# Attention with routed experts on one core: sums of P for two steps in one pair, six visits per group

## The diff under test

The sums of a group stood at ten pairs, one at each; now two stand together at four pairs of a group's walk and one at each of two others. The experts' visits move to pairs without sums. The turning of the outputs moves from pairs 4 and 9 to pairs 3 and 10. Nothing else differs.

```diff
-PV_AT = {0: 8, 1: 9, 3: 0, 5: 1, 6: 2, 8: 3, 10: 4, 12: 5, 14: 6, 16: 7}
-VISIT_AT = {0: (15, 17), 1: (2, 4, 7, 9, 11, 15)}
+PV_AT = {5: (0, 1), 7: (2,), 9: (3, 4), 13: (5, 6), 16: (7,)}
+PV_LATE_AT = {1: (8, 9)}
+LAST_PV_AT = {0: (8,), 1: (9,)}
+VISIT_AT = {0: (14, 17), 1: (3, 6, 8, 11, 14, 17)}
 for _n in range(2, 6):
-    VISIT_AT[_n] = (2, 4, 7, 9, 11, 15, 17)
-VISIT_AT[6] = (2, 4, 7, 9, 11)
-MAX_AT, OUT_AT = 13, {4: 1, 9: 0}
+    VISIT_AT[_n] = (0, 3, 6, 8, 11, 14, 17)
+VISIT_AT[6] = (0, 3, 6, 8, 11)
+MAX_AT, OUT_AT = 13, {3: 1, 10: 0}
...
-        if p in PV_AT and (n if p > 1 else n - 1) in range(NG):
-            w.append(("pv", n if p > 1 else n - 1, PV_AT[p]))
+        late = LAST_PV_AT if n == NG else PV_LATE_AT if n else {}
+        w.extend(("pv", n - 1, s) for s in late.get(p, ()))
+        if n < NG:
+            w.extend(("pv", n, s) for s in PV_AT.get(p, ()))
```

## The program it belongs to

```python
xn = layernorm(x)                                   # x: (2, 1024, 128), float32
q, k, v = xn @ Wq + bq, xn @ Wk + bk, xn @ Wv + bv  # 16 query heads, 4 key/value groups, 8 wide
q, k = rope(q), rope(k)
scores = where(causal, q @ k.T / sqrt(8), -inf)     # per head: 1024 x 1024
attn = softmax(scores) @ v
out_attn = attn @ Wo + bo
topv, topi = top_k(xn @ Wg.T, 2)                    # 8 experts, 2 per token
comb = softmax(topv) placed at topi
h = silu(xn @ W1[e].T + b1[e]) * (xn @ W2[e].T + b2[e])
out_ffn = sum_e comb[:, e] * (h @ W3[e].T + b3[e])
out = x + out_attn + out_ffn
```

## The kernel as it stood

| | |
|---|---|
| median of three runs | 394.41 us (393.36 to 395.66) |
| the profiled execution's own time | 391.29 us |
| its span | 389.5 us |
| TensorE matmul busy | 291.5 us (75%), 2297 instructions |
| VectorE busy | 299.6 us (77%) |
| ScalarE busy | 218.7 us (56%) |
| GpSimd busy | 179.7 us (46%) |
| granted TensorE clock, mean | 0.873 of full |
| chain that ended last | PE 49%, DVE 14%, SPq 12%, ACT 10% |

### Profiler output for the unedited kernel

One profiled execution on the slowest core, in us unless ns is written; L12 is line 12 of the kernel. 1 busy time (PEld: TensorE's weight loads), 2 busy tenths in 40 slices (PEclk: granted clock), 3 DMA queues, 4 the chain that ended last, 5 costly groups with the idle time before them and its releaser, 6 DMA issues.

```text
span 389.5 us, 7824 instructions
## 1 busy us (share of the span) xinstructions
PE 291.5 (75%) x2297; PEld 141.4 (36%) x2297; DVE 299.6 (77%) x980; ACT 218.7 (56%) x484; POOL 179.7 (46%) x241
## 2 busy tenths in 40 slices
PE   0494143230686799979989998999999899998994
PEld 0251020000112345535535553554455355362342
DVE  3999589770558498988898888889888988863932
ACT  1144300000455388767877885877788678746861
POOL 5301300374565056645556853866475558421111
PEclk9998555555569699999999998999999899997999
DMA  8201399646011154424343442554254330026021
GB/s 265 83 3 56 101 127 141 139 136 184 27 36 48 43 135 128 149 58 132 104 114 110 141 134 60 149 156 129 68 155 132 113 90 15 23 69 158 0 62 48
DMA packets 37789, 39.16 MB, mean 101 GB/s; under 512 B 5362, under 2 KB 29042, under 8 KB 37620
## 3 DMA queue, kind: packets, MB, share of 16 engines
q1 hardware_dynamic: 35332, 33.93, 34.0%
q0 software_dynamic: 2272, 4.67, 3.6%
q10 hardware_dynamic: 144, 0.07, 0.2%
HBM read 28.20 MB, written 10.26 MB: 99 GB/s over the span
## 4 chain that ended last, share of the span: by engine, by line
PE 49%; DVE 14%; SPq 12%; ACT 10%; issue 5%; DMA 5%; POOL 4%; DVEq 0%; ACTq 0%; POOLq 0%
PE bank L1168 13%; PE bank L1191 10%; PE bank L1135 9%; ACT pt L669 8%; PE bank L1110 5%; DVE xs L773 4%; PE bank L1209 4%; SPq L409 3%; POOL rows_by_expert L580 3%; SPq L469 3%; SPq L494 2%; DVE mx_a L776 2%; DVE xn L886 2%; PE bank L1178 2%; PE bank L1150 2%
## 5 line engine op out<-in xcount | busy, mean ns | idle before, releaser
L669 ACT ACTIVATE pt<-bank 128x512 f32<-128x512 f32 x288 | 156.4, 595 | 118.9 <-PE bank L1135 107.5
L773 DVE CUSTOM_DVE_ANT_0 xs<-bank,cn 128x512 f32<-128x512 f32 (+3 forms) x256 | 111.7, 486 | 23.5 <-PE bank L1110 21.8
L776 DVE TENSOR_REDUCE mx_a<-bank 128x1 f32<-128x512 f32 x128 | 82.5, 681 | 14.8 <-PE bank L1110 13.9
L1110 PE MATMUL bank<-ks,qs 48*128 48x512 bf16 (+3 forms) x384 | 63.4, 366 | 38.9 <-DVE mx_a L776 17.8
L1168 PE MATMUL bank<-pt,vt 128*32 128x512 f32 (+3 forms) x768 | 84.2, 528 | 1.2 <-POOL pt L563 1.0
L563 POOL TENSOR_SCALAR_AFFINE_SELECT pt<-pt 128x512 f32<-128x512 f32 x64 | 40.2, 640 | 87.2 <-ACT pt L669 86.5
L1135 PE MATMUL bank<-qs,ks 51*128 51x512 bf16 (+3 forms) x336 | 52.0, 349 | 24.8 <-DMA qs<-mrow 13.3
L580 POOL DMA_INDIRECT rows_by_expert<-xn,row_i x32 | 30.9, 965 | 40.3 <-DMA rows_by_expert<-blank 31.2
L1191 PE MATMUL bank<-xg_t,w_up 128*128 128x128 f32 x312 | 46.1, 292 | 0.0
L1135 PEld LDWEIGHTS bank<-qs,ks 51*128 51x128 bf16 x336 | 13.1, 94 | 84.8 <-ACT pt L669 56.3
L587 POOL DMA_INDIRECT outputs_by_token<-y,xg x39 | 39.2, 1005 | 8.9 <-issue 4.9
(11 more groups left out here) (126 smaller groups left out, 262.4 us busy)
## 6 DMA issues: line engine op xcount, KB each, us to landing
w_up<-in_wa SPq DMA_DIRECT2D x39, 258.0 KB, 2.7
w_down<-in_wd SPq DMA_DIRECT2D x39, 128.0 KB, 2.8
xg<-rows_by_expert SPq DMA_DIRECT2D x13, 193.5 KB, 3.3
rows_by_expert<-blank SPq DMA_DIRECT2D x3, 645.0 KB, 12.9
cn<-in_const SPq DMA_DIRECT2D x1, 1796.0 KB, 11.1
qs<-q_parts SPq DMA_DIRECT2D x16, 96.0 KB
xs<-in_x SPq DMA_DIRECT2D x2, 512.0 KB, 5.8
qs<-q_parts SPq DMA_DIRECT2D x16, 64.0 KB
```

Of the source, the lines that this page charges most:

```text
L669: nc.scalar.activation(pt[:, g % 4, at:at + 512], p_bank[u % 2][:, :], ACT.Exp).then_inc(exp_done, 1)
L773: ins = dve.tensor_tensor_reduce(junk[:, r % len(r_bank), c:c + w], src, cnc("mask")[:, 512 - w:512], 1.0, MASKED, ALU.add, ALU.max, dst)
L776: ins = dve.tensor_reduce(dst, src, AX_X, ALU.max)
L1110: mm = pe.matmul(d[:, c:c + w], qs[rows, slot, q0:q0 + P], ks[rows, slot, s0:s0 + w], start=True, stop=True)
```

## On the chip

Change in run time: +7.3%.

The changed kernel takes 422.5 us (median of 4 runs, 417.66 to 423.87) against 393.88 us for the kernel before beside it (389.92 to 395.66). The ratio is 1.0733 with a 95% interval of 1.0661 to 1.0804: slower by about 28 us. The profiled execution took 423.1 us with a span of 421.3 us, 31.8 us above the span before. The runs of a kernel spread by 1 to 2%. The visits are not six in every group: the second group has six, the third to the sixth have seven each, after as before.

What follows compares the result with a forecast made beforehand. The prediction took the kernel as bound by TensorE and its exchange with ScalarE, pair by pair. A net 2.1 us per group over seven groups with scores gives 15 us; 394.4 + 15 gives 409 us, range 398 to 417 us.

Steps and rivals of the forecast that it cites:

- a pair can't fall under 1.56 us: Every pair of P units: ScalarE's two exponentials (1.08 us) and the turn-round (0.54 us) set a floor of 1.56 us.
- the doublings cost 3.8 us per group: Pairs given a second sum: three add up to 1.05 us each, that of the last two steps about 0.64 us.
- the covered wait on VectorE: At the turning of the maxima: sums placed ahead cover TensorE's wait on VectorE, giving back 0.69 us per group.
- restarts: On TensorE: sums back to back should save restarts, 0.5 us per group in all, as an estimate.
- a turning of outputs: One turning moves from an experts' pair to an empty one, giving back about 0.5 us per group, as an estimate.
- No buffer becomes a new wait: The four P buffers are free at least two pairs before they are needed, so no added wait.
- the last group would change by about nothing on balance: The last group, which has no scores, adds about nothing; only the seven groups with scores give 15 us.
- The way to the other side: Doubled sums let VectorE and ScalarE clear backlogs, restarts cost more: groups shrink 0.5 us, 391 us; faster by over 0.5%: 0.14.
- the term for the doubled sums in the middle groups: Per group with scores: 3.8 us of doublings less what comes back leaves 2.1 us, against 35.2 us per group.

## Looking back

### Why the prediction had the direction right and the size wrong

The forecast was 409 us (398 to 417) for a kernel that takes 422.5 us; 15 us slower was forecast and 28 us measured. The main cause of the outcome is the one forecast: two sums in one pair lengthen that pair, and the pair they leave mostly doesn't get shorter. With the sums alone doubled in the kernel before it took 407.5 us against 391.6 us, 16 us more (1.85 us in each middle group, and 6.0 us in the last one, where the lower clock has a part). A second cause, which the forecast had ruled out, is that the loads of the row maxima come late: issued first again, they gave back 7 us in the changed kernel (415.3 us) and 11 us once the sums stood apart (408.2 to 396.7 us). What was left of the change then, the new places of the visits and of a turning, took 5 us (ratio 1.0139, 1.0062 to 1.0216). Beside doubled sums these places cost only 0.1 us per group (37.61 against 37.51 us).

- That a pair can't fall under 1.56 us, because of ScalarE's two exponentials and the turn-round. Right. The emptied pairs last 1.56 to 1.68 us in the mean of five groups, and with four sums cut to 32 columns in the kernel before, a shortened pair still lasted 1.57 us.
- That the doublings cost 3.8 us per group (three of them 1.05 us, one 0.64 us), and that 1.7 us comes back: 0.69 us through the covered wait on VectorE, 0.5 us through restarts, 0.5 us through a turning of outputs, which leaves 2.1 us. Right in sum, with luck in the parts: with the loads issued first, where the turnings are moved too, the mean group grew by 1.95 us, and by 1.85 us with the sums alone doubled. For the restarts no row was given; the runs show that two sums take 1.93 us where one takes 1.07 us, 0.2 us less than twice. With the sums alone doubled the four doubled pairs grew by 3.35 us. The covered wait of 0.69 us is gone, but its pair was at the floor already (1.62 us). What came back, came in the pairs behind the turning and ahead of it: pair 14, now without its sum and its wait on VectorE, fell from 2.52 to 1.56 us, and pairs 11 and 15 fell by 0.26 us each. The forecast's 0.5 us for the moved turning was tested by no run alone. In the changed kernel the doubled pairs last 2.07, 2.48, 2.39 and 2.61 us, that is 0.5 to 1.0 us above the floor.
- "No buffer becomes a new wait: the four P buffers are free at least two pairs before they are needed." This step failed. The P buffers are indeed no wait (no exponential of the changed kernel waits for a sum), but they weren't the only thing that the move touched. A visit now stands at pair 14, where SyncE issues the loads of the maxima, and SyncE works its list in order: it waits there for the `down` of that pair to free a weight buffer. The loads left 2.3 us after their data was ready (211.3 to 213.61 us; 2.3 to 3.2 us in five groups), and the first pair of each of six groups waited for them, by 0.4 to 1.9 us. In the kernel before none of these six did. With the loads issued first the mean group falls from 39.33 to 37.61 us. The Trainium skill, "DMA: Bandwidth & Descriptors", § Rules for kernel authors, advises to issue a DMA early and to wait on its semaphore late. The trace agrees: in the kernel before, issued at 202.76 us right behind VectorE, the same loads are waited for by nobody in that group.
- That the last group would change by about nothing on balance. This step failed too. The last group takes 44.8 us where it took 37.0 us, and 43.0 us with the sums alone doubled in the kernel before. It ran at the lower level of the clock for 15 us where that had been 4 us, and there a pair of sums takes 3.6 us and not 1.9 us. Most of the growth goes with the clock and not with the doubling: a kernel with single sums that had 25 us at the lower level took 45.7 us there, and one with 6 us took 39.8 us. For the doubling 1 to 3 us are left, as an estimate from the last groups with 15 or 16 us at the lower level (43.0 and 44.8 us doubled, 42.0 us single). Why the lower level lasted longer stays open, as does whether it caused the growth or only went with it: no run held the clock alone. With the last group's sums alone put back the changed kernel took 419.6 us, an interval (1.0511 to 1.0724 of before) that overlaps that of the changed kernel.
- The way to the other side, that restarts are worth more than counted and that backlogs are worked off. It shows in part, in the 0.96 us and twice 0.26 us that came back at pairs 14, 11 and 15, and never wins: no run with doubled sums was faster than its counterpart with single ones. The Trainium skill, "Perfetto Trace Analysis", § Matmul Optimizations, wants matmuls executed back to back in batches, as the engine scales its power by its use. Here the measurement decides: the sums in batches of two brought hardly more clock (a mean of 0.876 granted, before 0.873), TensorE stood idle in the emptied pairs, and the kernel took 16 us more.

So the term for the doubled sums in the middle groups was right (2.1 us forecast, 1.85 us measured per group). In the traces, the 31.8 us by which the span grew divide so: 18.4 us in the second to the sixth group, of which about 9.3 us are the doubled sums (five times 1.85 us), 8.6 us the late loads (five times 1.72 us) and 0.5 us the rest; 4.4 us in the seventh group and 7.8 us in the last, where both mix with the clock; and 1.3 us in the first group and ahead of it. The forecast had counted 2.1 us for the first group, which grew by 0.3 us.

### What to carry to other kernels

Where two engines hand a pair of buffers to and fro, the pair has a floor, and it is read from the time between the starts of two pairs where the first has little work. Moving work from one pair to another then costs nearly its full length at the new place unless it covers a wait there, and gives back at the old one only what that pair had above the floor (here nothing in most pairs, and 0.96 us in one that also held a wait). When a schedule table moves, walk every engine's copy of it, the DMA issuer's too: an urgent load that follows a load with a wait in the same list inherits that wait.

### What the runs showed of the hardware that was not expected

Taking work away from TensorE made the kernel slower. With four of ten sums per group cut to 32 columns in the kernel before, it took 404.1 us against 392.5 us, with a mean granted clock of 0.816 against 0.873. In one stretch TensorE was busy 1.64 us and then 1.94 us of 3 us, and the granted clock fell to its lower level (1.2 GHz of 2.4 GHz). The pair with an expert's visit that ran there took 4.76 us in the mean of five groups in place of 2.87 us, some 0.6 us of it (in the third group) a longer wait on VectorE. The Trainium skill, "TensorE: Matmul & The Clock Gate", § Part 1: The HAM clock gate, says that the throttled state is the default and that activity releases it, and has the same two levels; the trace agrees. The sums that a pair hides at no cost seem to be worth something after all, as activity; no run took the clock's part away by itself.

In the last group the lower clock lasted longer in every kernel with a changed order than in the kernel before. In the changed kernel 15 us of that group ran at it, in the kernel before 4 us, and in the other kernels with a changed order 6 to 25 us. In the 10 us from the pair ahead of that group on, TensorE was busy 8.1 us in the changed kernel and 8.5 us before; in the next 10 us 8.0 us at a mean clock of 0.69, and 9.6 us at 1.00. What sets the moment of the recovery these runs don't show.
